# Local-attention layers: the shifted state is made by DMA, the layer norm is applied by ScalarE, and the orders of four engines change

## The diff under test

- The shift matrix, the shift matmul and the copy out of `y_ps` go. Two DMAs issued by SyncE copy a sequence of `z` into `zs`: the first half of the features in place, the second half one partition further. The bank `y_ps` is then free once VectorE has added it to `z`.
- VectorE takes the statistics of all 128 features of `zs` in one instruction. It no longer applies the norm.
- ScalarE applies it in two steps: `zc = mean - zs`, then `xn = zc * rstd`. The sign is made good by negating the gains once at the start.
- The orders of TensorE, ScalarE, VectorE and GpSimd in a slot change. On TensorE the second values of T-1 and the second scores of T stand next to each other, and projections 2, 3 and 4 come after them.

```diff
 (SyncE)
+            def shift_z(T, n, par):
+                sp.wait_ge(z_attn, T + 1)
+                sp.wait_ge(xn_ready, T - 1)
+                sp.dma_start(zs[1:128, par:par + 1, D // 2:D], z[0:127, n:n + 1, D // 2:D]).then_inc(z_shifted[par], 16)
+                sp.dma_start(zs[:, par:par + 1, 0:D // 2], z[:, n:n + 1, 0:D // 2]).then_inc(z_shifted[par], 16)
-                with sp.Fori(1, NB // 2) as pair:
-                    move_v(L * NB + pair * 2, 0)
-                    move_v(L * NB + pair * 2 + 1, 1)
+                move_v(L * NB + 2, 0)
+                for n in range(NB - 2):
+                    shift_z(L * NB + n, n, n % 2)
+                    if n < NB - 3:
+                        move_v(L * NB + n + 3, (n + 1) % 2)
+                shift_z(L * NB + NB - 2, NB - 2, 0)
                 sp.wait_ge(y_full, L * NB + NB)
                 sp.dma_start(wo[:], ...).then_inc(ld_wo, 16)
+                shift_z(L * NB + NB - 1, NB - 1, 1)
 (TensorE)
-            def shift_state(T, src):
-                pe.wait_ge(z_attn, T + 1)
-                pe.matmul(y_ps[:, 0:D // 2], shift[:], src, start=True, stop=True).then_inc(sh_full, 1)
 def slot:
                         project(T + 1, 0)
                     if behind >= 1:
                         p_transpose(T - 1, 1)
-                    if front_on:
-                        project(T + 1, 1)
                     if first:
                         qk_transpose(T, 2)
+                    if front_on:
+                        project(T + 1, 1)
+                    if behind >= 1:
+                        att_transpose(T - 1, 0)
                     qk_transpose(T, 3)
-                    if behind >= 2:
-                        shift_state(T - 2, tile_of(z, n - 2, D // 2))
                     if behind >= 1:
                         values(T - 1, 1 - par, 1)
-                    if front_on:
-                        project(T + 1, 2)
-                    if behind >= 1:
-                        att_transpose(T - 1, 0)
-                    scores(T, par, 1)
                     if not front_on:
                         f_transpose(0, tr_ps)
-                    if front_on:
+                    scores(T, par, 1)
+                    if front_on:
+                        project(T + 1, 2)
                         project(T + 1, 3)
                         qk_transpose(T + 1, 0)
+                        project(T + 1, 4)
+                    p_transpose(T, 0)
                     if behind >= 1:
                         att_transpose(T - 1, 1)
-                    p_transpose(T, 0)
-                    if front_on:
-                        project(T + 1, 4)
+                    if front_on:
                         qk_transpose(T + 1, 1)
                         project(T + 1, 5)
                     values(T, par, 0)
 (ScalarE)
+            def ln_center(T, par):
+                act.wait_ge(xn_ready, T - 1)
+                act.activation(zc[:, par], zs[:, par], ACT.Identity, scale=-1.0, bias=mean_var[:, par, 0:1]).then_inc(zc_ready, 1)
+            def ln_apply(T, n, par):
+                act.wait_ge(rstd_ready, T + 1)
+                act.wait_ge(zc_ready, T - NB + 1)
+                act.activation(tile_of(xn, n), zc[:, par], ACT.Copy, scale=rstd[:, par:par + 1]).then_inc(xn_ready, 1)
 tail:
                 act.preload_act_table_set("natural_log_exp_and_others")
                 ln_std(T - 2, 0)
                 ln_std(T - 1, 1)
+                ln_center(T - 2, 0)
+                ln_center(T - 1, 1)
+                ln_apply(T - 2, n - 2, 0)
+                ln_apply(T - 1, n - 1, 1)
                 act.preload_act_table_set("gelu_and_others")
 (VectorE)
-                def ln_stats(T, n, par):
-                    dve.wait_ge(sh_full, T + 1)
-                    dve.tensor_copy(xs[:, par], y_ps[:, 0:D // 2]).then_inc(xs_ready, 1)
-                    dve.bn_stats(stats[:, par, 0], tile_of(z, n, 0, D // 2))
-                    dve.wait_ge(xs_ready, T + 1)
-                    dve.bn_stats(stats[:, par, 1], xs[:, par]).then_inc(stat_done, 1)
+                def ln_stats(T, par):
+                    dve.wait_ge(z_shifted[par], (T - par) * 16 + (32 - 16 * NB))
+                    dve.bn_stats(stats[:, par], zs[:, par]).then_inc(stat_done, 1)
-                def ln_apply(T, n, par):
-                    dve.wait_ge(rstd_ready, T + 1)
-                    for lo, src in ((0, tile_of(z, n, 0, D // 2)), (D // 2, xs[:, par])):
-                        last = dve.scalar_tensor_tensor(tile_of(xn, n, lo, lo + D // 2), src, mean_var[:, par, 0:1],
-                                                        rstd[:, par:par + 1].to_broadcast([128, D // 2]), ALU.subtract, ALU.mult)
-                    last.then_inc(xn_ready, 1)
```

More of the change, by code:

```diff
@@ L72, in build @@
         ident = sb("ident", [128, 128])
-        shift = sb("shift", [128, 128])
         band = sb("band", [128, 2 * WINDOW])
@@ L115, in build @@
         att_T = sb("att_T", [128, INNER // 128, NT])
-        xs = sb("xs", [128, 2, D // 2])
+        zs = sb("zs", [128, 2, D])
+        zc = sb("zc", [128, 2, D])
         x_res = sb("x_res", [128, NB, D])
@@ L153, in build @@
         x_att_T = sb("x_att_T", [128, NT])
-        stats = sb("stats", [128, 2, 2, 6])
+        stats = sb("stats", [128, 2, 6])
         mean_var = sb("mean_var", [128, 2, 2])
@@ L193, in build @@
         params_clear = sem("params_clear")
+        params_signed = sem("params_signed")
         param_ready = sem("param_ready")
@@ L227, in build @@
         z_attn = sem("z_attn")
-        sh_full = sem("sh_full")
-        xs_ready = sem("xs_ready")
+        z_shifted = [sem("z_shifted_even"), sem("z_shifted_odd")]
+        zc_ready = sem("zc_ready")
         stat_done = sem("stat_done")
@@ L347, in _ @@
             sp.dma_start(flat(frac_k[:]), t["fside_BxS2_0"].rearrange("b t -> (b t)").unsqueeze(0).to_broadcast([128, NB * NT])).then_inc(frac_ld, 16)
-            consts = [(shift[:], t["shift"]), (flat(rot[:]), t["rot"])]
+            consts = [(flat(rot[:]), t["rot"])]
             for w in range(NT // WINDOW):
@@ L411, in _ @@
                 sp.wait_ge(v_moved[par], 64 * (NB // 2) * LAYERS + (64 if par == 0 else 0))
+                sp.wait_ge(z_shifted[par], 32 * (NB // 2) * LAYERS)
             sp.wait_ge(ld_w2, 48 + 64 * LAYERS)
-        N_CONST = 16 * 8
+        N_CONST = 16 * 7
         N_PARAM = 16 * 8
@@ L426, in _ @@
             pe.sem_inc(y_full, NB)
-            pe.sem_inc(sh_full, NB)
             pe.sem_inc(ft_full, NF)
@@ L513, in att_transpose @@
                 if i == 0:
-                    pe.wait_ge(xs_ready, T)
+                    pe.wait_ge(z_attn, T)
                 for j in range(4):
@@ L710, in slot @@
                         p_transpose(T - 1, 1)
+                    if first:
+                        qk_transpose(T, 2)
                     if front_on:
                         project(T + 1, 1)
-                    if first:
-                        qk_transpose(T, 2)
+                    if behind >= 1:
+                        att_transpose(T - 1, 0)
                     qk_transpose(T, 3)
-                    if behind >= 2:
-                        shift_state(T - 2, tile_of(z, n - 2, D // 2))
                     if behind >= 1:
                         values(T - 1, 1 - par, 1)
+                    if not front_on:
+                        f_transpose(0, tr_ps)
+                    scores(T, par, 1)
                     if front_on:
                         project(T + 1, 2)
-                    if behind >= 1:
-                        att_transpose(T - 1, 0)
-                    scores(T, par, 1)
-                    if not front_on:
-                        f_transpose(0, tr_ps)
-                    if front_on:
                         project(T + 1, 3)
                         qk_transpose(T + 1, 0)
+                        project(T + 1, 4)
+                    p_transpose(T, 0)
                     if behind >= 1:
                         att_transpose(T - 1, 1)
-                    p_transpose(T, 0)
                     if front_on:
-                        project(T + 1, 4)
                         qk_transpose(T + 1, 1)
@@ L761, in _ @@
                 f_up(1, 1)
-                shift_state(T - 1, tile_of(z, n - 1, D // 2))
                 x_transpose(T, behind=0)
@@ L800, in _ @@
             act.sem_inc(rstd_ready, NB)
+            act.sem_inc(xn_ready, NB)
             act.sem_inc(ft_evac, NF)
@@ L984, in slot @@
                         p_out(T - 1, 1)
+                    if first:
+                        qk_out(T, par, 2)
                     if front_on:
                         square_chunk(T + 1, 1)
-                    if first:
-                        qk_out(T, par, 2)
                     qk_out(T, par, 3)
@@ L991, in slot @@
                         norms(T + 1, 0)
+                    exps(T, 0)
+                    if front_on:
+                        v_out(T + 1, 1 - par, 0)
```

(87 more changed lines are left out.)

## The program it belongs to

```python
def shift_tokens(t):
    a, s = jnp.split(t, 2, -1)
    s = jnp.pad(s, ((0, 0), (1, 0), (0, 0)))[:, :-1]
    return jnp.concatenate([a, s], -1)

def ffn_layer(x, g, bln, W1, b1, W2, b2):
    mu = x.mean(-1, keepdims=True)
    var = ((x - mu) ** 2).mean(-1, keepdims=True)
    xn = (x - mu) / jnp.sqrt(var + 1e-05) * g + bln
    hg = xn @ W1 + b1
    a, gate = jnp.split(hg, 2, -1)
    return a * jax.nn.gelu(gate, approximate=False) @ W2 + b2

for i in range(DEPTH):       # 6
    x = attn_layer(shift_tokens(x), Wqkv[i], q_scale[i], k_scale[i], Wo[i]) + x
    x = ffn_layer(shift_tokens(x), ln_g[i], ln_b[i], W1[i], b1[i], W2[i], b2[i]) + x
```

## Where the time went without the edit

| | before |
|---|---|
| median of 3 runs | 1885.37 us (1882.39 to 1887.41) |
| profiled execution | 1884.77 us, span 1883.0 us |
| TensorE (PE) busy | 1731.8 us, 92% |
| VectorE (DVE) busy | 1608.4 us, 85% |
| ScalarE (ACT) busy | 1388.1 us, 74% |
| GpSimd (POOL) busy | 1333.5 us, 71% |
| granted TensorE clock, mean share of full speed | 0.986 |

### Profiler output for the unedited kernel

The page is one execution under the profiler, slowest core; times in us unless marked ns, Lnnn a source line. Parts: engine busy times, 40 slices in busy tenths (PEclk is TensorE's granted clock), DMA queues, the critical chain, the costliest instruction groups (busy, mean ns, idle before and its releaser), DMA issues.

```text
span 1883.0 us, 85178 instructions
## 1 busy us (share of the span) xinstructions
PE 1731.8 (92%) x33584; PEld 1370.8 (73%) x33584; DVE 1608.4 (85%) x3868; ACT 1388.1 (74%) x3701; POOL 1333.5 (71%) x1226
## 2 busy tenths in 40 slices
PE   5999789998899998899998999998999999999997
PEld 3555477777778877777886787877778777777876
DVE  6788789998589997699996799995899995899985
ACT  4788667886678776678875677785788775778865
POOL 4455578887388886578885688884788883888872
PEclk9899799999999999999999999999999999999999
DMA  5000111111211111211111211110211110211111
GB/s 132 6 6 4 44 39 42 34 34 36 63 42 34 45 34 25 74 43 34 34 42 29 69 40 42 34 35 24 81 36 34 45 35 24 76 41 34 34 36 49
DMA packets 59088, 77.47 MB, mean 41 GB/s; under 512 B 16608, under 2 KB 31674, under 8 KB 57914
## 3 DMA queue, kind: packets, MB, share of 16 engines
q1 hardware_dynamic: 58938, 75.36, 15.2%
HBM read 22.63 MB, written 1.05 MB: 13 GB/s over the span
## 4 chain that ended last, share of the span: by engine, by line
PE 56%; DVE 12%; POOL 11%; issue 10%; ACT 9%; SPq 1%; POOLq 0%; DMA 0%; DVEq 0%; ACTq 0%
PE y_ps L524 9%; PE s_ps L476 8%; PE proj_ps L455 7%; PE tr_ps L465 6%; POOL qk L1518 6%; PE proj_ps L457 5%; PE pv_ps L506 4%; PE proj_ps L456 4%; ACT square L818 4%; DVE by_cos L1091 3%; PE s_ps L698 3%; DVE by_sin L1091 3%; DVE sumsq L1103 3%; PE y_ps L516 2%; POOL p_sb L1535 2%
## 5 line engine op out<-in xcount | busy, mean ns | idle before, releaser
L1511 POOL TENSOR_TENSOR qk<-by_cos,by_sin 128x512 f32<-128x512 f32 x388 | 498.5, 1285 | 198.8 <-DVE by_sin L1091 198.0
L1518 POOL TENSOR_TENSOR qk<-qk,inv_norm 128x512 f32<-128x512 f32 x388 | 405.2, 1046 | 83.5 <-ACT inv_norm L824 68.5
L818 ACT ACTIVATE square<-proj_ps 128x512 f32<-128x512 f32 x364 | 217.6, 598 | 110.3 <-PE proj_ps L457 93.0
L455 PE MATMUL proj_ps<-w_hi,x_hi 128*128 128x512 f32 x546 | 269.2, 493 | 22.4 <-DVE by_sin L1091 19.7
L1091 DVE TENSOR_TENSOR by_cos<-proj_ps,tab 128x512 f32<-128x512 f32 x364 | 249.6, 686 | 35.3 <-ACT square L818 33.3
L465 PE MATMUL tr_ps<-ident,qk 128*128 128x128 f32 x1544 | 238.6, 277 | 40.7 <-POOL qk L1518 25.6
L1103 DVE TENSOR_REDUCE sumsq<-square 128x8 f32<-128x512 f32 x388 | 262.0, 675 | 0.0
L465 PEld LDWEIGHTS tr_ps<-ident,qk 128*128 128x128 f32 x1544 | 181.3, 142 | 110.6 <-POOL qk L1518 78.0
L1091 DVE TENSOR_TENSOR by_sin<-proj_ps,tab 128x512 f32<-128x512 f32 x364 | 247.3, 679 | 0.0
L1524 POOL TENSOR_TENSOR s_sb<-s_sb,row_max 128x512 f32<-128x512 f32 x192 | 205.2, 1069 | 31.9 <-DVE row_max L1122 31.0
L457 PE MATMUL proj_ps<-w_hi,x_lo 128*128 128x512 f32 x546 | 218.0, 399 | 0.0
(11 more groups left out here) (173 smaller groups left out, 4101.6 us busy)
## 6 DMA issues: line engine op xcount, KB each, us to landing
arena<-v SPq DMA_DIRECT2D x388, 130.0 KB, 2.4
w_raw<-in_L_ffn_Wqkv SPq DMA_DIRECT2D x7, 1536.0 KB, 6.6
wo<-in_L_ffn_Wo SPq DMA_DIRECT2D x7, 512.0 KB, 3.9
w_raw<-in_L_ffn_W SPq DMA_DIRECT2D x7, 341.0 KB, 6.0
c_in<-in_ctx SPq DMA_DIRECT2D x16, 64.0 KB, 1.8
xn<-in_fside_BxS SPq DMA_DIRECT2D x1, 1024.0 KB, 5.9
out<-z SPq DMA_DIRECT2D x4, 256.0 KB, 3.1
w<-in_L_ffn_W SPq DMA_DIRECT2D x12, 64.0 KB
```

The costliest lines, as they stand in the source:

```text
L455: pe.matmul(ps[:], x_hi[:], w_hi[:, col], start=True, stop=False)
L818: act.activation(square[:, c % 2, :], ps[QK_AT[c] % 2][:], ACT.Square).then_inc(squared, 1)
L1511: pool.tensor_tensor(heads(qk[:, c, :]), heads(by_cos[:, c % 2, :]), heads(by_sin[:, c % 2, :])[:, :, ::-1, :], ALU.add).then_inc(qk_added, 1)
L1518: pool.tensor_tensor(ap, ap, inv_norm[:, c, :].unsqueeze(2).to_broadcast([128, 8, DH]), ALU.mult).then_inc(qk_ready, 1)
```

## On the chip

Run time went up by 5.0%.

| | before | after |
|---|---|---|
| median | 1884.71 us (1882.39 to 1887.41, 4 runs) | 1978.1 us (1969.91 to 1986.5, 4 runs) |
| ratio, 95% interval | | 1.0496 (1.0473 to 1.0518) |
| span of the profiled execution | 1883.0 us | 1984.6 us |
| VectorE busy | 1608.4 us | 1490.9 us |
| ScalarE busy | 1388.1 us | 1443.3 us |

A forecast was written before the change was run, and what follows sets the result against it. The prediction took VectorE to pace the slots, then TensorE after the change: 90 slots times 0.7 us gives 63 us, layer ends about even with a few us lost, near -60 us in sum, so 1825 us, range 1795 to 1862.

The forecast's parts named there:

- that the data would be there in time: In the slots: statistics wait seven instructions of about 0.6 us behind the addition, so shifted data arriving late was held less likely.
- the 2.4 us that one move takes from issue to landing: On the DMA queue: a move of values takes 2.4 us to land; the shift DMAs are issued behind the moves.
- The rival that the prediction named: In the slots: late shift data stalls VectorE, 0.3 us lost in each of 90 slots, about 1912 us; chance of slower 0.09.
- the forecast 1.3 us: VectorE per slot: 1.12 us of applying and about 0.2 us of copy and statistics go, some 1.3 us.
- The 13.1 us that the prediction gave it: VectorE per slot: its need after the change, about 13.1 us.
- the bound of 12.8 us: ScalarE per slot: two added instructions cost at most 1.3 us, so it ends near 12.8 us.
- TensorE then decides: In the slots after the change: TensorE sets the length, with a floor estimated near 13.5 us.
- That VectorE set the pace before: In the slots before: VectorE, busy 13.89 of 14.40 us, sets the pace, with TensorE at 13.96 us close behind.
- the freed slot 13.7 us: Slot after the change: TensorE's floor near 13.5 us, 13.7 us with waits that stay.
- 0.7 us: Gain per slot: about 0.7 us, over 90 slots (about 15 in each of six layers) 63 us.
- not 60: Whole kernel: the sum of gains and losses is near -60 us.
- The layer's end: At each layer's end: 2.91 us of VectorE applying goes, four ScalarE instructions and a DMA come; about even, few us lost.

## Looking back

### Why the prediction was wrong

The prediction was 1825 us, a gain; the kernel took 1978.1 us, a loss of 5%. The cause is the wait of VectorE for the shifted state, which comes late because its DMAs are issued behind four others and because its copy of 127 rows is slow. After the change all 96 norm statistics wait for the shift DMA, 149.3 us in total, where the norm's first step waited 5.1 us in total for the shift matmul before. With the two shift DMAs issued ahead of the four moves of values, and nothing else changed, the waits fall to 20.1 us and the time to 1858.47 us, 1.2% below the kernel before. With the order kept and only 112 of the 127 rows copied the time is 1856.6 us.

- **The step that failed: that the data would be there in time.** The statistics wait for two DMAs that copy the state just added to, and these are issued behind the moves, four DMAs that copy the values. The prediction gave VectorE four or five microseconds of other work between the addition and the statistics, and took that to be enough. The work was there: 4.95 us. The data needed 6.31 us. The prediction set this work against the 2.4 us that one move takes from issue to landing, and added up neither the issues nor the shift's own copy. The moves are four instructions, which SyncE issues one after another in 2.40 us; the eviction of values that releases them (ScalarE's copy out of the projection's bank) ends 0.4 us ahead of the end of the addition, so that they come first. Then the first shift DMA takes 0.62 us to issue, and 3.25 us pass from the second one's issue to the data.
- **What made the shift slow by itself.** Its 127 rows ran at 18 GB/s for 1.9 us, while 128 rows of the same length ran at up to 178 GB/s. The prediction had no term for this. With 112 of the rows copied, in the same place on the queue, the copy ran at up to 185 GB/s and VectorE's wait in the steady slots went. So two causes add up, the four moves ahead and the slow copy, and the wait in the slots needs both. The Trainium skill's page "DMA: Bandwidth & Descriptors", section "Why a DMA increments its semaphore by 16 and not by 1", states that a DMA from this queue is spread over the largest number of engines up to 16 that divides the outer dimension of both its sides, and that 127 partitions go to one engine. The trace agrees: 18 GB/s for 127 rows, ten times that for 112 or 128.
- **How a wait of 1.4 us cost 0.78 us a slot, and more at the edges.** In the steady slots the statistics stand in VectorE's order ahead of the multiplication that frees TensorE's projection bank, and the eviction of values that comes later in the slot releases the next moves and, behind them, the next shift. That closes a loop of 15.18 us against a slot of 14.40 us before. With that eviction put ahead of the norm's first step on ScalarE (`zc`, 0.40 us) the slot took 14.75 us, the link's length less. The 60 steady slots lost 47.2 us of the 101.6 us. Another 37.3 us were lost in the first two and the thirteenth of the 15 distances between the additions of a layer. In one of these the issue of a move took 1.68 us instead of 0.60 us, TensorE stood for 2.40 us, and its passes then took 0.43 us instead of 0.23 us, at a granted clock of 0.53; in a steady slot it stood 1.03 us in that place and the clock stayed at 1.00. With 112 rows copied behind the moves these distances were still 11.1 us longer than before, with 127 rows copied ahead of them 5.4 us shorter, so there the place on the queue counts by itself. How the 37.3 us divide between late data and clock was not separated, and why single issues of a move are slow is open.
- **The rival that the prediction named was the one that happened**: data later than VectorE's other work, priced at 0.3 us a slot and 1912 us. It was held unlikely and priced too low: the steady slot lost 0.78 us, and the other slots lost more.
- **What held, and what was not shown.** VectorE was relieved by the forecast 1.3 us: with the shift issued first it is busy 12.57 us in a slot, against 13.89 us before. The 13.1 us that the prediction gave it do not follow from its own terms, as 13.89 - 1.3 is 12.6; they are what is left of the whole slot, 14.40 - 1.3. ScalarE's load grew little, from 11.48 to 12.05 us, under the bound of 12.8 us. TensorE then decides, as forecast: busy 13.75 us of 13.87 us. That VectorE set the pace before is not shown: TensorE was busy 13.96 us of that slot and held 56% of the chain against VectorE's 12%, and the orders of four engines changed together with the work.
- **What would have been too large anyway.** The prediction gave the freed slot 13.7 us; it is 13.87 us, a gain of 0.53 us instead of 0.7 us. Even with no shift DMA at all (the norm working on a tile of zeros) the kernel took 1842.07 us, 41 us less than before and not 60.
- **The layer's end, taken as about even with a few us lost.** The last two distances of a layer and the way to the next one sum to 452.3 us before and 465.0 us after the change, 12.7 us lost. With the shift issued ahead of the moves they are 457.2 us, 5 us lost, and without any shift DMA 444.0 us. The difference is not the price of every DMA: with 112 rows copied, still behind the moves, they are 443.7 us. At the layer's end the issue of the second shift DMA took 2.37 to 2.74 us behind the copy of 127 rows and 0.60 us behind 112 rows. How much of the 13 us this issue makes was not separated. A kernel with the shift first and all rows copied at the faster rate was not run.

### What to carry to other kernels

When a matmul or a copy is replaced by a DMA, sum the whole way of the data: what stands ahead on the issuing queue, each issue by itself, the copy at its own rate, and issue to landing; then set the sum against the work that the waiting engine has until then. Place the DMA on the queue by when its data is needed, not by when its source is ready, and look at the rate of a copy in a trace before relying on it: here 127 rows and 128 differed tenfold. A wait in an engine's fixed order costs its time again in every slot when its release hangs on work behind it, as here: look in the chain for an instruction that comes back once a slot.

### What the runs showed of the hardware

- 127 rows of 256 bytes moved at 18 GB/s and 128 rows at up to 178 GB/s, on the same queue and between the same tiles.
- A move's issue on SyncE took 0.48 to 0.60 us in the steady slots, so four in a row held the queue for 2.40 us; single ones took 1.68 us and more.
- The issue of the second shift DMA took 0.90 us (median of 96) behind the copy of 127 rows and 0.61 us behind 112 rows.
- VectorE's two applying instructions, on 64 columns each, took 1.12 us together before; ScalarE's two steps on all 128 columns took 0.40 and 0.39 us.
